# Causal mask of attention scores: 64x64 triangles in a row half and two contraction rows, in place of 128-row mask products

### Which function is being tuned?

```python
scores = jnp.einsum('bqhd,bkhd->bhqk', q, k) / jnp.sqrt(jnp.float32(D))
causal = jnp.tril(jnp.ones((T, T), dtype=bool))
scores = jnp.where(causal, scores, jnp.float32(-1e+30))
p = jax.nn.softmax(scores, axis=-1)
y = jnp.einsum('bhqk,bkhd->bqhd', p, v).reshape(B, T, C)
```

### What does the change do?

The mask of a 128x128 diagonal block is split. Its upper right 64x64 quarter (the far keys, in the future of all of the lower 64 queries) is written by two more contraction rows of Q and K: two rows of 0, 1 and -1e30 that are loaded once per row half into all lanes. The two 64x64 triangles on the diagonal are written after the scores by two products of 64 rows by 64 columns, in the row half that the scores used. The maximum rows of the turned scores move two rows down, and the turned scores contract over 52 rows in place of 50.

```diff
-SROWS = 6 * D
+PROWS = 6 * D
+SROWS = PROWS + 2
 TROWS = SROWS + 2
...
-        masks = sb("masks", [P, 2, P])
-        masks_b = sb("masks_b", [P, 4, P], BF16)
+        masks = sb("masks", [P, HALF])
+        masks_b = sb("masks_b", [P, 4, HALF], BF16)
...
                     sp.wait_ge(zeroed, 32 * GROUPS_G)
+                    far_keys()
...
+            def far_keys():
+
+                for n, stack in enumerate((stack_q, stack_k)):
+                    for r in range(2):
+                        rows = slice(HALF * r + PROWS, HALF * r + SROWS)
+                        sp.dma_start(stack[rows, :], far_in[n]).then_inc(far_rows, 16)
...
             pe.wait_ge(prep_act, 10)
+            pe.wait_ge(far_rows, 64)
...
                 return pe.matmul(bank[:, k * w:(k + 1) * w], QS[rows, lane, pair, q], KS[rows, lane, pair, 0:w],
-                                 start=False, stop=True, skip_group_check=True)
+                                 start=(k == 0), stop=True, skip_group_check=True)
...
-            def score_mask(n):
-
-                bank = ps[:, n % 2, :]
-                if n < 4:
-                    pe.matmul(bank, ident_b[:], masks_b[:].rearrange("p k c -> p (k c)"), start=True, stop=False,
-                              skip_group_check=True)
-                else:
-                    pe.matmul(bank.rearrange("p (h k c) -> p h k c", h=2, k=2)[:, :, 1, :], ident_b[:],
-                              masks_b[:, 0:2, :], start=True, stop=False, skip_group_check=True)
+            def near_keys(n):
+
+                r, (heads, w) = n % 2, (4, P) if n < 4 else (2, T)
+                rows = slice(HALF * r, HALF * (r + 1))
+                bank = ps[:, n % 2, :].rearrange("p (h k) -> p h k", h=heads)
+                for q in range(2):
+                    part = slice(HALF * q, HALF * (q + 1))
+                    ins = pe.matmul(bank[part, :, w - P + HALF * q:w - P + HALF * (q + 1)],
+                                    ident_b[rows, rows], masks_b[rows, 0:heads, :], start=False, stop=True,
+                                    skip_group_check=True)
+                return ins
...
                 if one:
                     pe.wait_ge(s_max.sem, s_max.done(one[0], n - 1))
-                    score_mask(n)
...
                     if one and k < (4 if n < 4 else 2):
-                        sc = score(one[1], n, k)
+                        score(one[1], n, k)
...
                 if one:
-                    sc.then_inc(s_S.sem, 1)
+                    near_keys(n).then_inc(s_S.sem, 1)
...
-    mask = np.stack([np.where(k > q, -1e30, 0.0), np.where(q > k, -1e30, 0.0)], 1).astype(np.float32)
+    mask = np.where(np.arange(HALF)[None, :] > np.arange(P)[:, None] % HALF, -1e30, 0.0).astype(np.float32)
+    t = np.arange(T)
+    far = np.stack([[t < HALF, (t >= P) & (t < P + HALF)], [(t >= HALF) & (t < P), t >= P + HALF]])
+    bits = np.where(far, np.array([1.0, -1e30], np.float32).view(np.uint32).reshape(2, 1, 1) >> 16, 0).astype(np.uint16)
+    far = np.tile(bits, (1, 1, LANES * HP)).view(np.float32)
```

More of the change, by code:

```diff
@@ L154, in model_kernel @@
 def model_kernel(nc, x_in, params_in, w_in, w_out, w_ffn, disha2, w_kvr, w_o, w_qk, w_v, w_proj,
-                 w_router, w_up, w_down, ident_in, rope_in, mask_in, pick_in, before_in, block_in, code_in, out):
+                 w_router, w_up, w_down, ident_in, rope_in, mask_in, far_in, pick_in, before_in, block_in, code_in, out):
     x_tiles = x_in.rearrange("(n p) c -> p n c", p=P)
@@ L332, in model_kernel @@
         zeroed = sem("zeroed")
+        far_rows = sem("far_rows")
         s_turnG, s_xTG, s_rt, s_lg = (signal(k) for k in ("s_turnG", "s_xTG", "s_rt", "s_lg"))
@@ L608, in constants @@
             def constants(c, u, turn):
-                copies = [(masks_b[:, k, :], masks[:, 0, :]) for k in range(4)]
+                copies = [(masks_b[:, k, :], masks[:]) for k in range(4)]
                 copies += [(before_b[:], before[:]), (ones_b[:], ones[:, 0:P]), (XN[:, :, 2 * C], codes[:])]
@@ L1430 @@
         "w_down": g[F + "expert_proj"].reshape(E, FB, P, C).transpose(2, 0, 1, 3).reshape(P, E * FF),
-        "ident": np.eye(P, dtype=np.float32), "rope": rope, "mask": mask,
+        "ident": np.eye(P, dtype=np.float32), "rope": rope, "mask": mask, "far": far,
         "pick": np.tile(np.arange(E, 0, -1, dtype=np.float32), (P, 1)),
```

### What did one profiled run look like?

How to read it: one execution, slowest core, us unless ns; L and a number is a source line. 1 busy time by engine, 2 the same in 40 slices (tenths; PEclk the granted TensorE clock), 3 DMA queues, 4 the chain that set the end, 5 groups by cost and what they waited for, 6 DMA issues and landing times.

```text
span 676.0 us, 12608 instructions
## 1 busy us (share of the span) xinstructions
PE 525.8 (78%) x3786; PEld 298.8 (44%) x3787; DVE 408.1 (60%) x1087; ACT 320.4 (47%) x553; POOL 280.7 (42%) x320
## 2 busy tenths in 40 slices
PE   0757565865577769999999999997736899989994
PEld 0424453432334433344444444444636366555663
DVE  4257688899587777667877777742864322222221
ACT  1859576641245540455655555574212344433441
POOL 0335522653158870233444434454226166622222
PEclk9979786887877775599999999999965699999997
DMA  7000060000013565022231221104002233121200
GB/s 220 0 0 1 18 280 1 0 1 1 0 34 93 137 151 148 2 73 74 51 87 57 66 75 48 48 3 187 1 32 94 71 99 93 60 79 53 58 27 10
DMA packets 35656, 42.82 MB, mean 63 GB/s; under 512 B 6799, under 2 KB 29970, under 8 KB 34848
## 3 DMA queue, kind: packets, MB, share of 16 engines
q1 hardware_dynamic: 30272, 34.40, 17.6%
q0 software_dynamic: 2752, 6.32, 2.7%
q10 hardware_dynamic: 2592, 1.61, 0.8%
HBM read 24.44 MB, written 17.99 MB: 63 GB/s over the span
## 4 chain that ended last, share of the span: by engine, by line
PE 48%; issue 16%; DVE 14%; POOL 9%; SPq 4%; ACT 3%; DMA 2%; DVEq 2%; POOLq 0%; ACTq 0%
PE ps L1355 10%; PE ps L1261 7%; PE ps L1209 6%; PE ps L1371 4%; POOL XN L519 3%; PE ps L1229 3%; PE ps L1364 3%; PE ps L1143 3%; PE ps L1272 3%; SPq L386 2%; PE ps L1217 2%; POOL rv L501 2%; PE ps L1226 2%; SPq L407 2%; PE ps L1325 2%
## 5 line engine op out<-in xcount | busy, mean ns | idle before, releaser
L995 DVE TENSOR_REDUCE M<-ps 128x2 f32<-128x512 f32 (+1 forms) x192 | 125.9, 684 | 43.6 <-PE ps L1209 41.7
L730 ACT ACTIVATE Pt<-ps 128x1024 f32<-128x1024 f32 x96 | 98.1, 1025 | 76.0 <-PE ps L1217 75.2
L544 POOL TENSOR_SCALAR_AFFINE_SELECT Pt<-Pt 128x512 f32<-128x512 f32 (+1 forms) x96 | 75.5, 787 | 129.1 <-ACT Pt L730 129.1
L1098 DVE TENSOR_TENSOR gv<-tr,ps 128x512 f32<-128x512 f32 x38 | 26.1, 687 | 98.9 <-ACT tr L768 98.9
L1209 PE MATMUL ps<-stack_k,stack_q 48*128 48x256 bf16 (+1 forms) x512 | 82.1, 265 | 0.0
L1355 PE MATMUL ps<-stack_q,stack_k 128*128 x152 | 75.4, 620 | 1.8 <-ACT stack_k L762 1.8
L1217 PE MATMUL ps<-stack_q,stack_k 50*128 50x128 bf16 (+1 forms) x512 | 73.2, 254 | 0.0
L586 POOL DMA_INDIRECT out<-stack_k x38 | 37.5, 987 | 81.2 <-DVE stack_k L1108 79.6
L1261 PE MATMUL ps<-Pt,Vx 128*32 128x128 f32 (+1 forms) x1024 | 63.3, 342 | 4.9 <-ACT xs L721 4.0
L1178 PE MATMUL ps<-ga,W_qk 128*128 128x512 f32 x64 | 42.4, 822 | 21.4 <-DVE mix L964 17.3
L1130 PE MATMUL ps<-ident,xs 128*128 128x128 f32 x128 | 23.1, 311 | 33.0 <-ACT xs L662 17.1
(11 more groups left out here) (153 smaller groups left out, 993.2 us busy)
## 6 DMA issues: line engine op xcount, KB each, us to landing
qk_parts<-Pt SPq DMA_DIRECT2D x64, 96.0 KB, 2.2
stack_k<-sorted_rows SPq DMA_DIRECT2D x38, 128.5 KB, 2.1
stack_q<-qk_parts SPq DMA_DIRECT2D x32, 96.0 KB
stack_k<-qk_parts SPq DMA_DIRECT2D x32, 96.0 KB
sorted_rows<-stack_q SPq DMA_DIRECT2D x2, 1285.0 KB, 9.6
sorted_rows<-stack_q SPq DMA_DIRECT2D x2, 1156.5 KB, 7.1
X<-in_x SPq DMA_DIRECT2D x8, 256.0 KB, 7.5
stack_q<-qk_parts SPq DMA_DIRECT2D x32, 64.0 KB
```

The costliest lines, as they stand in the source:

```text
L544: pool.affine_select(part, part, pattern=[[0, 2 * nh], [1, P]], compare_op=ALU.is_ge, fill=zero, base=0, channel_multiplier=-1).then_inc(s ...
L730: nc.scalar.activation(Pt[:, (NG * u + g) % PTS, :].rearrange("p (k n) -> p k n", k=2), ps[:, 2 + 2 * (g % 2):4 + 2 * (g % 2), :], ACT.Exp ...
L995: dve.tensor_reduce(to, src, AX_X, ALU.max).then_inc(s_max.sem, 1)
```

### What were the times without the change?

| | before |
|---|---|
| time, median of 3 runs | 678.01 us (676.92 to 678.79) |
| profiled execution | 677.73 us, span 676.0 us |
| busy: TensorE, VectorE, ScalarE, GpSimd | 525.8, 408.1, 320.4, 280.7 us |
| 128-row masks of 256 columns in 300 to 440 us of the span | 25.1 us in 89 instructions |
| 128-row masks of 512 columns in the same stretch | 18.4 us in 48 instructions |
| first scores of the whole span | 82.1 us in 512 instructions |

### Faster or slower?

The edit cost 12.0% of the run time.

The kernel after takes 758.59 us (median of 4 runs, 756.03 to 764.5) against 677.97 us before: ratio 1.1202, 95% interval 1.1135 to 1.1269. It is 12% slower. The profiled execution took 764.5 us, its span is 762.7 us; it is the slowest of the four, so the spans differ by 86.7 us where the medians differ by 80.6.

What follows compares the result with a forecast made beforehand. The prediction took TensorE to set the pace in the attention loop, VectorE close behind; 1.1 us per sequence times 16 is 18 us, plus 3 us at low clock, 21 off 678: 657 us, 648 to 669 in 8 cases of 10.

Steps and rivals of the forecast that it cites:

- its way to the other side: Score banks: the two small products run one after the other, each with exposed load, delaying every maximum 0.1 us; 688 us; slower 0.06.
- the first 40 us of the loop at 0.62: Attention loop start: granted clock 0.62, where TensorE is the only limit and each mask costs nearly twice as much.
- 3 us of gain for the slow part: First 40 us of the attention loop: dearer masks at the low clock save 3 us more.
- 0.15 to 0.2 us per pass in place of 0.31 or 0.42: Each score bank: two 64x64 products run together hold a row half 0.15 to 0.2 us; the old mask 0.31 or 0.42.
- 2.1 us per sequence in all in place of 4.2: TensorE in the attention loop: new products take about 2.1 us per sequence, old masks 4.2 us.
- what VectorE lets through at 1.1 us: Attention loop: VectorE's maxima hold TensorE back, about half its idle time stays; 1.1 us saved per sequence, times 16 is 18 us.
- Its 9.8 us of TensorE per sequence: Attention loop after the change: TensorE needs some 9.8 us per sequence, hardly more than VectorE.
- The two more contraction rows: Score products: the two extra contraction rows add no columns.
- The loads of these rows: Before the loop: the four new row loads go out long before they are waited for.

### Why was the prediction wrong?

**The main cause.** The new diagonal products, which use 64 of TensorE's 128 rows, kept the granted clock at 0.50 (1.2 GHz) through the whole attention loop; before, it rose to 1.00 (2.4 GHz) near 290 us, some 40 us into the loop. With nothing changed but the contraction of these products, 128 rows in place of 64, at the same low-clock timing, the clock rose at 295.8 us and the kernel took 677.96 us (10 runs) in place of 758.59. With the 64-row products kept and an extra 128-row product or two in front of every pass, it rose too, and the kernel took 713.02 us. A sequence took 18.56 us after and 12.18 us before; the loop grew by 80.6 us, as much as 12.6 sequences of these 6.38 us, and before, some 13 of the 16 sequences ran at the high clock.

**The step that failed.** The forecast was 657 us, 21 us less, with 688 us as its way to the other side. It took the clock as given: the first 40 us of the loop at 0.62, then 1.00, as in the profile before, and it even counted 3 us of gain for the slow part; that the clock could be lost was not among its terms. The rise was not fixed; it hung on what TensorE executed there, and the change altered just that. With the 128-row masks only taken out, the clock still rose (663.98 us); with the 64-row products in their place it did not. The profile before had the warning: from 260 to 300 us TensorE was busy 39.39 of 40 us at a mean clock of 0.62, which was 0.50 to 290 us and 1.00 from there, so busy time alone does not bring the high clock at once.

**It is the rise that was lost, not the hold.** With extra 128-row products in the first four steps alone, the unchanged rest of the loop ran at 1.00 to its end, a sequence in 11.93 us, the whole in 696.36 us. This was run once.

The Trainium skill, "TensorE: Matmul & The Clock Gate", Part 1, says that the clock gate is set by how busy TensorE has been and that sustained matmuls release it. The trace agrees in so far as the kernel before, at 0.50 from 252.6 us, rose to 1.00 at 290.1 us, with TensorE busy 36.81 us in between, but not that being busy is enough: after the change TensorE was busy 50.00 of 50 us at 0.50. Here the measurement decides.

**The gain at equal clock was mis-sized too.** The forecast put the new products at 0.15 to 0.2 us per pass in place of 0.31 or 0.42, 2.1 us per sequence in all in place of 4.2, and what VectorE lets through at 1.1 us, 18 us in 16 sequences. (Its 9.8 us of TensorE per sequence is not quite its own sum: 48.09 of 50 us busy is 11.7 us of 12.2, less 2.1 is 9.6.) At full clock, in the kernel with 128-row products in the first four steps, the passes repeat after 0.50 and 0.56 us against 0.53 and 0.64 before. The timeline of that kernel:

```profile
380.30 0.28 PE L1220 MATMUL ps<-stack_k,stack_q 50*128 50x256 bf16 x1
...
380.42 0.27 PE L1220 MATMUL ps<-stack_k,stack_q 50*128 50x256 bf16 x1
...
380.62 0.24 PE L1240 MATMUL ps<-masks_b,ident_b 64*64 64x128 bf16 x2
380.80 0.28 PE L1220 MATMUL ps<-stack_k,stack_q 50*128 50x256 bf16 x1
...
385.79 0.23 PE L1220 MATMUL ps<-stack_k,stack_q 50*128 50x128 bf16 x1
...
386.35 0.23 PE L1220 MATMUL ps<-stack_k,stack_q 50*128 50x128 bf16 x1
```

Two scores of 256 columns in the same rows follow each other by 0.12 us, but the small product comes 0.20 us behind the second score, and the next score 0.18 us behind a product of 128 columns, of which the columns are some 0.05 us (a product of 256 columns holds 0.23 us there). By an estimate from these differences (0.20 - 0.12, and 0.18 - 0.05) about 0.1 us is lost at each change from one shape to the other. The old mask had the same two gaps (0.21 us behind a score, 0.20 us to the next one at 256 columns), so swapping one odd shape for another removed only columns. With the scores at 0.22 us, a pass spends 0.28 or 0.34 us on the mask, 8 x 0.28 + 4 x 0.34 = 3.6 us per sequence, not 2.1. The Trainium skill, "TensorEngine Tiling (Array Packing)", Key Properties, says that a change of tiling mode drains TensorE. The gaps fit that rule; no run here shows that a drain is what makes them. Of the 0.6 us that TensorE then saves, 0.25 us reach the end. Another 0.2 us are waits that were not there before: over ten sequences, 320 to 440 us, TensorE idles 4.5 us before the transposes of the maxima, 3.6 before, and 1.3 us before first scores, 0.0 before. So even at an unchanged clock the 18 us would have been some 4 us, 16 times 0.25, and in the kernel with the diagonal products over 128 rows, whose sequence takes 11.96 us, nothing of it shows in the time.

**What was right.** The two products of a bank do run side by side. In the kernel after, at the low clock, a pair of 128 columns each is followed by the next score after 0.25 us, a pair of 256 columns each after 0.35 us; the 128 more columns of both cost 0.10 us, about what 128 columns of one product cost there (the old mask of 512 columns made a pass 0.23 us longer than that of 256). So what the forecast named as the strongest way to a slower kernel, the two one after the other and 688 us, did not occur. The two more contraction rows cost nothing to be seen: the first scores of 256 columns still follow each other by 0.12 us. The loads of these rows held nothing back: the first maximum starts at 249.5 us against 250.7 before.

**What stays open.** How much work on all rows is needed; whether the rows or the part of the array in use is what counts, since 64x64 products side by side leave half of it empty; and whether it is the products or their weight loads, which went to 128 rows with them: no run tells these apart. The last 7 us, behind the loop, were not tested.

### What carries over to other kernels?

A granted clock in the profile before is a result of the instructions, not a property of a stretch: when a change replaces work on all rows of TensorE by work on half of them, ask whether the clock will still rise, above all where it rose late before. Doing the small product over all 128 rows with zeros took no longer here (0.78 us a pass at the low clock, against 0.79) and kept the clock. And a product of another shape amid a run of equal ones cost its two changes of shape here, about 0.1 us each at full clock, for the old product as for the new ones.

### What did the runs show of the hardware that was not expected?

TensorE was busy 273.45 of 277 us in the loop of the kernel after (249 to 526 us) and was granted 1.2 GHz from 251 us to 531 us. The same steps ran at 2.4 GHz to the end of the loop once they were entered at it (one run): which level they get depends on the level before. Nor does the high level need a full engine: without any mask TensorE was busy only 41.64 of 50 us, yet had a mean clock of 0.90, with short falls back to 0.50.

Stages that the change does not touch can get another clock as well. In the profiled execution with the diagonal products over 128 rows the loop was 1.8 us shorter than before (194.1 against 195.9 us), but what follows the last maximum took 235.4 us in place of 229.4, and from 480 to 540 us the clock was 0.54 against 0.63. That execution was 3 us slower than the median of its kernel, so some of the 6 us is its own; why the clock differs there was not tested. The medians of the two kernels are 677.96 and 677.11 us: the gain in the loop does not show in the time.
